# Transposing the attention weights with ordinary matmuls in place of transpose mode

**Profiler page.** How to read it: one execution, slowest core, us unless ns; L and a number is a source line. 1 busy time by engine, 2 the same in 40 slices (tenths; PEclk the granted TensorE clock), 3 DMA queues, 4 the chain that set the end, 5 groups by cost and what they waited for, 6 DMA issues and landing times.

```text
span 340.4 us, 5623 instructions; the slowest of 8 cores (334.2 to 340.4 us)
## 1 busy us (share of the span) xinstructions
PE 298.4 (88%) x1763; PEld 229.1 (67%) x1763; DVE 216.2 (64%) x590; ACT 161.6 (47%) x466; POOL 147.8 (43%) x108
## 2 busy tenths in 40 slices
PE   1797999999999999479798899988997898999981
PEld 1585788788888888343676576766675676766760
DVE  0452999393966002397444787877887787876655
ACT  3305362403030002369338777767786687644562
POOL 1454913494940000340643584549443944534310
PEclk9999999999999999759655999999999999999997
DMA  7945014514011000001799999999999998964013
GB/s 179 276 92 199 0 21 173 193 23 172 12 54 30 4 0 2 2 0 33 223 245 267 291 288 299 272 286 315 293 272 292 294 297 257 260 198 123 1 28 96
DMA packets 44619, 54.10 MB, mean 159 GB/s; under 512 B 4247, under 2 KB 42486, under 8 KB 43182
## 3 DMA queue, kind: packets, MB, share of 16 engines
q1 hardware_dynamic: 44066, 53.48, 53.7%
q10 hardware_dynamic: 524, 0.25, 0.3%
HBM read 27.76 MB, written 18.86 MB: 137 GB/s over the span
## 4 chain that ended last, share of the span: by engine, by line
DMA 27%; PE 12%; DVE 5%; ACT 3%; issue 2%; SPq 1%; DVEq 0%; ACTq 0%
DMA scratch_scores<-raw_sb 19%; DMA bd<-scratch_scores 9%; PE o_p L1152 3%; PE o_p L1121 2%; ACT e_sb L1211 2%; PE e_p L1134 2%; DVE x_neg L1275 1%; DVE e_t L979 1%; PE raw_p L1092 1%; PE raw_p L1171 1%; PE s_p L1107 1%; SPq L1011 1%; DVE y L1289 1%; ACT raw_sb L1204 1%; PE raw_p L1164 1%
## 5 line engine op out<-in xcount | busy, mean ns | idle before, releaser
L1074 POOL TENSOR_TENSOR e_sb<-e_sb,inverse 128x504 f32<-128x504 f32 x64 | 65.8, 1028 | 68.6 <-DVE inverse L1264 66.2
L375 PE MATMUL gram_p<-x_parts 128*128 128x512 f32 x336 | 83.3, 356 | 0.0
L1211 ACT ACTIVATE e_sb<-x_neg,neg_max 128x252 f32<-128x252 f32 x128 | 63.5, 498 | 38.3 <-DVE neg_max L1275 37.2
L1152 PE MATMUL o_p<-e_t,v_sb 128*32 128x128 f32 x512 | 67.8, 276 | 8.8 <-DVE y L1292 5.2
L375 PEld LDWEIGHTS gram_p<-x_parts 128*128 128x128 f32 x336 | 62.9, 188 | 10.7 <-issue 0.9
L1152 PEld LDWEIGHTS o_p<-e_t,v_sb 128*32 128x32 f32 x512 | 51.1, 110 | 20.2 <-issue 15.6
L1275 DVE CUSTOM_DVE_ANT_0 x_neg<-s_p,bd 128x252 f32<-128x252 f32 x128 | 48.2, 414 | 25.2 <-DMA bd<-scratch_scores 20.1
L316 POOL TENSOR_TENSOR x_raw<-x_raw,m_rows 128x3200 f32<-128x3200 f32 (+2 forms) x6 | 43.8, 7303 | 42.2 <-DMA x_raw<-in_x_rest 31.9
L1134 PE MATMUL e_p<-ident,e_sb 128*128 128x128 f32 x256 | 43.3, 293 | 2.0 <-POOL e_sb L1074 2.0
L378 PE MATMUL gram_p<-x_parts 128*128 128x512 f32 x112 | 44.1, 394 | 0.0
L1204 ACT ACTIVATE raw_sb<-raw_p 128x272 f32<-128x272 f32 x112 | 37.5, 383 | 9.3 <-PE raw_p L1092 9.2
(11 more groups left out here) (173 smaller groups left out, 322.0 us busy)
## 6 DMA issues: line engine op xcount, KB each, us to landing
scratch_scores<-raw_sb SPq DMA_DIRECT2D x32, 544.0 KB, 7.7
bd<-scratch_scores SPq DMA_DIRECT2D x32, 504.0 KB, 5.7
x_raw<-in_x_rest SPq DMA_DIRECT2D x4, 1600.0 KB, 7.3
q_stack<-parts SPq DMA_DIRECT2D x24, 128.0 KB, 6.8
k_stack<-parts SPq DMA_DIRECT2D x24, 128.0 KB, 6.8
x_raw<-in_x_rest SPq DMA_DIRECT2D x1, 1536.0 KB, 12.3
x_in<-in_x_own SPq DMA_DIRECT2D x2, 512.0 KB, 11.2
x_raw<-in_x_rest SPq DMA_DIRECT2D x1, 768.0 KB, 7.2
```

The source lines that it names most:

```text
L375: nc.tensor.matmul(gram_p[bank][:, 0:2 * lags * s.D], high, data[:, t + lag:t + lag + lags, :, :].rearrange("p t a c -> p (t a c)"), start ...
L1074: nc.gpsimd.tensor_tensor(data, data, inverse[:, n % E_SLOTS, :].unsqueeze(2).to_broadcast([s.TT, 2, s.T]), ALU.mult).then_inc(normed, 1)
L1152: last = nc.tensor.matmul(o_p[rows, place:place + s.TT], v_sb[:, b, j, head // 2, cols], e_t[:, n % 2, c:c + s.TT], start=(j == 0), stop=( ...
L1211: nc.scalar.activation(e_sb[:, n % E_SLOTS, a, 0:s.T], x_neg[:, n % 2, a, :], ACT.Exp, scale=-1.0, bias=neg_max[:, n % 2, a:a + 1], accum_ ...
```

**Starting point.**

| what | value |
|---|---|
| median of 3 runs | 342.02 us (341.76 to 343.97) |
| the profiled execution's own time | 342.24 us |
| its span on the slowest core | 340.4 us |
| TensorE matmul busy | 298.4 us, 88% of the span |
| VectorE busy | 216.2 us, 64% |
| ScalarE busy | 161.6 us, 47% |
| GpSimd busy | 147.8 us, 43% |
| DMA | 54.10 MB, mean 159 GB/s |

**Task.**

```python
matrix_bd = jnp.matmul(q_v, p.transpose(0, 1, 3, 2))
matrix_bd = rel_shift(matrix_bd)[:, :, :, :T] * scale
scores = jnp.matmul(q_u, k.transpose(0, 1, 3, 2)) * scale + matrix_bd
attn = jax.nn.softmax(scores.astype(jnp.float32), axis=-1).astype(x.dtype)
out = jnp.matmul(attn, v)
out = out.transpose(0, 2, 1, 3).reshape(B, T, Hh * d)
return out @ Wo + bo
```

**Change tried.** The four transposes of a step keep their operands, the weights as the stationary operand and the identity as the moving one, and lose the flag `is_transpose`.

```diff
                         last = nc.tensor.matmul(e_p[n % 2][:, c:c + s.TT],
                                                 e_sb[:, n % E_SLOTS, i, PARTS * j:PARTS * (j + 1)],
-                                                ident[0:s.TT, 0:s.TT], start=True, stop=True, is_transpose=True)
+                                                ident[0:s.TT, 0:s.TT], start=True, stop=True)
                 last.then_inc(e_turned, 1)
```

**Predicted.** The prediction took TensorE to become the bound instead of the DMA: 5 us at the end plus 17 us in the DMA-paced part, 22 us, and 1 or 2 us of waits over 342 us, giving 365 us, between 357 and 373.

**After the run.** Slower: a run takes 6.4% more time than it did.

| what | before | after |
|---|---|---|
| median | 342.48 us (6 runs, 341.50 to 347.86) | 364.51 us (6 runs, 363.83 to 365.25) |
| ratio, with its 95% interval | | 1.0642 (1.0606 to 1.0677) |
| the profiled execution's own time | 342.24 us | 363.83 us |
| its span on the slowest core | 340.4 us | 362.0 us |
| TensorE matmul busy | 298.4 us, 88% | 330.1 us, 91% |

The kernel became 22.03 us slower by the medians. On core 2 TensorE is busy 31.7 us longer and idle 10.1 us less, and 31.7 - 10.1 = 21.6 us is the difference of the two spans.

The account below looks back on a forecast made before the run.

Parts of the forecast that it names:

- The count: Transposes in the 64 attention steps: without transpose mode, 512 instructions in place of 256, two per ordinary fp32 product.
- The price: Four transposes of a step: 1.09 us as the output projections take, against 0.58; about 0.51 us more per step, 33 us in all.
- The bound: 190 to 305 us: TensorE replaces the DMA as bound; about 28 us added, 10.5 us idle absorbs part, some 17 us remain.
- The end: Behind about 305 us, where TensorE alone carries the chain: the last nine transposed steps pay in full, some 5 us.
- The step that missed: Attention's idle time on TensorE: some of it survives as waits for other engines, adding 1 or 2 us.

**Why the prediction was right, and which of its steps missed.**

The main cause of the 22.03 us is that the transposes became 512 TensorE instructions in place of 256, at about the same time each, on an engine that had little idle time left: the four transposes of a step went from 0.58 to 1.09 us, and TensorE went from 27.25 busy us in 30 to 30.00 in 30 (250 to 280 us).

- The count. The forecast read two instructions per ordinary fp32 product off the value products and the output projections, and 512 came. That the count is what costs was shown from both sides. With the transposes left in transpose mode but issued twice, the kernel took 361.26 us, 18.0 us more than the kernel before in the same series. With transpose mode off and the operands rounded to fp32r, which makes one instruction each, four took 0.59 us at the 2.4 GHz level. Each of these matmul instructions has a weight load of its own (256 loads before, 512 after), so the runs don't separate the cost of the loads from that of the products. The Trainium skill, in "FP8 and Floating Point Precision", section TensorE Precision Notes, counts four passes through the array for true fp32. The trace shows two instructions per ordinary fp32 product, and no run here shows passes.
- The price. The forecast took 1.09 us for four from the output projections, the nearest ordinary fp32 product in the kernel, and 1.09 us was measured. The Trainium skill, in "TensorE: Matmul & The Clock Gate", section Terms, calls transpose mode four times faster for FP32. By that the four would have taken 4 x 0.58 = 2.32 us, an estimate; the trace has 1.09, a factor of 1.88, and the measurement decides.
- The bound. The forecast said that TensorE would take over from the DMA and that about 10.5 us of idle time would absorb a part. TensorE's idle time from 190 to 310 us was 9.89 us before and none after, and the DMA, which carried the chain of waits over 27% of the span before, left it. With only half of the transposes ordinary the kernel took 348.46 us, 5.2 us more and a quarter of the full cost: of about 64 x 0.23 = 14.7 us of added TensorE work some 9.5 us were absorbed.
- The end. The forecast had the last nine steps, where TensorE alone carries the chain, pay about 5 us. With these nine alone ordinary the kernel took 348.75 us against 343.30, and the 95% interval of the ratio makes that 4.0 to 8.0 us more.
- The step that missed: "some of the idle time will survive as waits for other engines, 1 or 2 us". None did. From 190 to 345 us of the changed kernel the windows show TensorE busy without a gap, and the waits for VectorE's copies (7.7 us before) and GpSimd's products (2.0 us before) are gone. In the chain before, VectorE's pieces stand behind those of the DMA, so these waits were probably the DMA's lateness passed on; no run took that apart.
- A term that was left out: the first steps run at the 1.2 GHz level, where the forecast priced all 64 at the 2.4 GHz level. From 165 to 190 us the granted clock was 0.53 before (core 2) and 0.50 after (core 6). The first fence is of the timeline before and the second of the chain of waits after, on these cores, both at that start:

```profile
184.88 1.11 PE L1134 MATMUL e_p<-ident,e_sb 128*128 128x128 f32 x4
185.92 0.58 PE L1107 MATMUL s_p<-k_stack,q_rows 64*128 64x256 f32 x1
```

```profile
181.42 2.00 PE e_p L1134 x8
184.18 2.00 PE e_p L1134 x8
186.93 2.00 PE e_p L1134 x8
```

Before, four transposes took 185.92 - 184.88 = 1.04 us there; after, they took 2.00. On core 6 three steps thus cost 3 x 0.96 = 2.9 us and not the 1.5 that 0.51 a step gives, 1.4 us more. On core 2, which ends as late, only two steps took 2.00 us and the third took 1.11, so there the term is about 0.5 us. These 0.5 to 1.4 us and the 1 or 2 us of waits that did not survive have opposite signs and are of like size. The forecast of 365 us came out at 364.51 with both in it: the sum was right in its large terms, and that the small ones nearly cancel is luck.

**What to carry to other kernels.**

Read the instruction count of a like operation in the same trace before changing an operand type or a mode: one matmul in the source may be one instruction or two. When the DMA carries the chain of waits, ask how much idle time the next engine has; here it was 2.75 of 30 us, and with half of the transposes ordinary 0.81 - 0.58 = 0.23 us more per step on TensorE were enough to move the bound. The share of an engine in the chain of waits says what was last, not how far behind the next one is: before, TensorE had 12% of the chain and was busy for 88% of the span.

**What was not expected of the hardware.**

With the transposes as single ordinary instructions, their operands rounded to fp32r, the granted clock fell in the middle of attention on two of the eight cores of the profiled run (0 and 6), and the kernel took 389.33 to 414.12 us in five runs. The timeline of the slowest core shows the moment (idle time before an instruction in brackets):

```profile
243.10 0.66 PE L1137 MATMUL e_p<-ident_r,e_r 128*128 128x128 f32 x4
...
245.13 0.66 PE L1137 MATMUL e_p<-ident_r,e_r 128*128 128x128 f32 x4
247.46 1.61 PE L1155 MATMUL o_p<-e_t,v_sb 128*32 128x128 f32 x8 [1.66 <-DVE y L1295]
...
249.74 1.11 PE L1137 MATMUL e_p<-ident_r,e_r 128*128 128x128 f32 x4
...
253.38 1.11 PE L1137 MATMUL e_p<-ident_r,e_r 128*128 128x128 f32 x4
```

A wait of 1.66 us for VectorE comes first, and from then on the same instructions take 1.11 us in place of 0.66; the clock stays at 0.50, the 1.2 GHz level, until behind 350 us, although from 250 us on TensorE is busy 10.00 of every 10 us. A wait as long does not do this by itself: the kernel before has waits of up to 1.7 us for VectorE in the same stage and keeps its 1.00 on the slowest core, and core 3 of this run kept it through a stretch of 8.80 busy us in 10. The clock also rose later: from 190 to 200 us all eight cores show 0.50 to 0.59 and four of them (1, 4, 5 and 7) reached 1.00 only after 210 us, where all cores of the kernel before show 1.00 from 190 us on. What in this kernel makes the difference was not tried and stays open: both the type and the mode of the transposes are other than before. The kernels with fp32 transposes, in either mode and with either count, showed a clock of 0.98 to 1.00 on every core from 220 to 310 us.
